# A four-block graph network: the last layer norm's pass on ScalarE in place of VectorE

### Which function is being tuned?

```python
def _layernorm(x, axis=-1, eps=1e-05):
    m = jnp.mean(x, axis=axis, keepdims=True)
    v = jnp.var(x, axis=axis, keepdims=True)
    return (x - m) / jnp.sqrt(v + eps)

x = _layernorm(x + _L0_gnn_ref(x, adj), axis=-1)                 # tanh/artanh scaled aggregation
x = _layernorm(x + _L1_gnn_ref(x, adj, nodemask, ...), axis=-1)  # five steps of a gated recurrent unit
x = _layernorm(x + _L2_gnn_ref(x, adj, W, b), axis=-1)           # degree-normalised aggregation
x = _layernorm(x + _L3_gnn_ref(x, adj, ...), axis=-1)            # relu(conv) on a normed input
return x
```

### What was edited?

The pass that scales and shifts the last norm's tile `v4` is taken out of VectorE's slot and done by ScalarE's helper `apply`, between its third norm's pass and its tanh. Scale, shift, slots and semaphores stay as they are.

```diff
@@ ScalarE
                 for q, g in due(b, t, POST_X3, -1):
                     ge(act, ln3_ready, G * q + g + 1)
                     apply(res, res, ln3, g, x3_ready)
+                for q, g in due(b, t, POST_OUT, -1):
+                    ge(act, ln4_ready, G * q + g + 1)
+                    apply(v4, v4, ln4, g, out_ready)
                 for p in due_batch(b, t, PRE_BALL, 1):
@@ VectorE
                 for p in due_batch(b, t, PRE_LN, 1):
                     ln_dve(dve, st1, ln1, ln1_step, LN_STEPS, p, st1_done, x1_ready)
-                for q, g in due(b, t, POST_OUT, -1):
-                    ge(dve, ln4_ready, G * q + g + 1)
-                    for c in range(C):
-                        last = dve.tensor_scalar(v4[:, g, c], v4[:, g, c], col(ln4[:, RSTD], g, c),
-                                                 col(ln4[:, SHIFT], g, c), ALU.mult, ALU.add)
-                    last.then_inc(out_ready, 1)
                 for p, g in due(b, t, PRE_DEG, 1):
```

### Where does the old version spend its time?

One profiled execution on the slowest core, in us unless ns is written; L12 is line 12 of the kernel. 1 busy time (PEld: TensorE's weight loads), 2 busy tenths in 40 slices (PEclk: granted clock), 3 DMA queues, 4 the chain that ended last, 5 costly groups with the idle time before them and its releaser, 6 DMA issues.

```text
span 1129.3 us, 21335 instructions
## 1 busy us (share of the span) xinstructions
PE 984.9 (87%) x6252; PEld 603.3 (53%) x6252; DVE 893.9 (79%) x2390; ACT 895.6 (79%) x2001; POOL 782.8 (69%) x875
## 2 busy tenths in 40 slices
PE   3379979998999899998999899998999899999454
PEld 2334535565655475465655475465656475556353
DVE  3537588878899888998899888997899888876644
ACT  4498859987999789987999799987999798867332
POOL 3476748768797777877787777877697775854341
PEclk9679999999999999999999999998999999999667
DMA  4033233322524351332423241332423231432001
GB/s 114 19 102 86 51 83 116 82 45 48 159 50 94 57 131 58 93 71 51 150 58 83 56 130 58 93 75 45 151 67 76 57 86 38 105 67 63 28 20 38
DMA packets 204340, 86.18 MB, mean 76 GB/s; under 512 B 140624, under 2 KB 191952, under 8 KB 204240
## 3 DMA queue, kind: packets, MB, share of 16 engines
q1 hardware_dynamic: 204240, 85.10, 30.6%
HBM read 17.90 MB, written 8.39 MB: 23 GB/s over the span
## 4 chain that ended last, share of the span: by engine, by line
PE 44%; DVE 19%; POOL 13%; ACT 12%; issue 10%; SPq 1%; DMA 0%; DVEq 0%; POOLq 0%; ACTq 0%
POOL d_s L451 3%; PE p_n L955 3%; PE p_r L959 3%; PE p_agg L976 3%; PE p_n L956 3%; PE p_r L955 3%; PE p_n L959 3%; PE p_r L956 3%; PE p_a L1027 3%; DVE p_z L740 2%; PE p_b L1037 2%; PE p_z L959 2%; PE p_z L956 2%; PE p_z L955 2%; PE p_b L1038 2%
## 5 line engine op out<-in xcount | busy, mean ns | idle before, releaser
L516 POOL TENSOR_TENSOR hs_st<-h_st,hs_st 128x512 f16<-128x512 f32 x128 | 148.7, 1162 | 108.6 <-ACT hs_st L612 107.8
L451 POOL TENSOR_TENSOR d_s<-h_st,c_s 128x512 f32<-128x512 f32 x128 | 163.1, 1274 | 59.4 <-ACT c_s L626 59.4
L726 DVE SCALAR_TENSOR_TENSOR p_n<-p_n,bias_hn,r_s 128x512 f32<-128x512 f32 x160 | 120.6, 753 | 104.5 <-ACT r_s L560 99.5
L607 ACT ACTIVATE p_z<-p_z,bias_rz,down 128x512 f32<-128x512 f32 x160 | 119.7, 748 | 43.1 <-PE p_z L959 42.7
L560 ACT ACTIVATE r_s<-p_r,bias_rz,down 128x512 f32<-128x512 f32 x160 | 123.8, 774 | 9.9 <-PE p_r L959 6.7
L553 ACT ACTIVATE res<-res,ln 128x128 f32<-128x128 f32 x256 | 104.8, 484 | 26.8 <-POOL ln L472 16.6
L626 ACT ACTIVATE c_s<-p_n,bi,down 128x512 f32<-128x512 f32 x160 | 122.9, 768 | 0.0
L740 DVE TENSOR_TENSOR p_z<-p_z,d_s 128x512 f32<-128x512 f32 x160 | 110.4, 690 | 13.3 <-POOL d_s L451 13.3
L612 ACT ACTIVATE hs_st<-h_st 128x512 f16<-128x512 f32 x128 | 80.1, 626 | 48.1 <-DVE h_st L744 47.2
L751 DVE TENSOR_TENSOR agg_lo<-p_agg,agg_hi 128x512 f16<-128x512 f32 x160 | 108.8, 680 | 8.5 <-ACT agg_hi L564 8.5
L744 DVE TENSOR_TENSOR h_st<-p_z,c_s 128x512 f32<-128x512 f32 x160 | 110.6, 691 | 5.5
(11 more groups left out here) (209 smaller groups left out, 3037.5 us busy)
## 6 DMA issues: line engine op xcount, KB each, us to landing
x_in<-in_x_dram SPq DMA_DIRECT2D x32, 256.0 KB, 3.0
adj_in<-in_adj_dram SPq DMA_DIRECT2D x32, 256.0 KB, 3.0
adjT_mid<-adjT_pre SPq DMA_DIRECT2D x32, 256.0 KB, 3.1
x_post<-x_pre SPq DMA_DIRECT2D x32, 256.0 KB, 2.5
adjT_post<-adjT_mid SPq DMA_DIRECT2D x32, 256.0 KB, 2.8
out_dram<-v SPq DMA_DIRECT2D x32, 256.0 KB, 2.3
n_st<-hs_st SPq DMA_TRANSPOSE x128, 3.1
res<-in_L_gnn_weight_dram SPq DMA_DIRECT2D x1, 320.0 KB, 5.3
```

Source lines behind the costliest of these rows:

```text
L451: pool.tensor_tensor(d_s[:, u % 2], h_old[:, u % G], c_s[:, u % 2], ALU.subtract).then_inc(d_ready, 1)
L516: pool.tensor_tensor(hs_st[:, u % G, 1], h_st[:, u % G], hs_st[:, u % G, 0], ALU.subtract)\
L607: act.activation(p_zg[t % 2][:, :], p_zg[t % 2][:, :], ACT.Sigmoid, bias=bias_rz[:, 1:2], scale=down[:, 1:2]).then_inc(z_ready, 1)
L726: dve.scalar_tensor_tensor(out=p_n[t % 2][:, :], in0=p_n[t % 2][:, :], scalar=bias_hn[:, 0:1], in1=r_s[:, t % 2], op0=ALU.add, op1=ALU.mul ...
```

### How long did it take before?

| what | value |
|---|---|
| time, median of 3 runs | 1131.5 us (1129.36 to 1132.46) |
| the profiled execution: its own time, its span | 1131.11 us, 1129.3 us |
| TensorE matmul busy | 984.9 us (87%) |
| VectorE busy | 893.9 us (79%) |
| ScalarE busy | 895.6 us (79%) |
| GpSimd busy | 782.8 us (69%) |
| candidate product on VectorE (L726), 160 of them, mean of one | 753 ns |
| last norm's pass on VectorE (L860), 128 of them, min/median/max | 329/340/1307 ns |
| the same kind of pass on ScalarE (L553, res), 256 of them, mean of one | 484 ns |

### What did the forecast say?

ScalarE was taken to set the pace in slots 5 to 8. Five batches at about 3.0 us (15 us) plus 1.6 at the end made 16.6 us; less a little for hidden waits, 1147 us, range 1136 to 1156.

### Faster or slower?

Slower: a run takes 2.3% more time than it did.

The changed kernel took 1156.57 us (median of 4 runs, 1156.32 to 1156.94), and the kernel before 1131.08 us beside it: a ratio of 1.0226, with a 95% interval of 1.0209 to 1.0244, so 25.5 us slower. The profiled execution took 1156.45 us, with a span of 1154.7.

The account below looks back on a forecast made before the run.

Parts of the forecast that it names:

- waits that might hide a part: Elsewhere in the loop, a wait may hide part of ScalarE's backlog, so a little comes off the 16.6 us sum.
- About 3.0 us per batch remain.: Slots 5 to 9: ScalarE gets 6.1 us more, absorbs 1.1 in idle time, and TensorE's slack takes 2.0.
- The idle time of 1.1 us: ScalarE's empty queue between the sigmoids of slots 8 and 9, 0.45 + 0.31 + 0.35 us, absorbs part of the passes.
- The stall was expected in slot 9: Slot 9's sigmoid comes about 5.0 us later, against 2.0 us of slack before TensorE's candidate matmuls.
- In five batches: 15 us.: Output passes meet a full pipeline of recurrent and preparing work in five batches, about 3.0 us each: 15 us.
- At the end 1.6 us more.: Last batch's sixteen passes stand alone: VectorE did them in 4.82 us, ScalarE needs 6.4, so 1.6 us more.
- What VectorE gains: Slot 6's candidate product cost TensorE 1.85 us; relief is worth little, as slot 7's sigmoid follows ScalarE's full queue.
- The strongest way to the other side: TensorE sets the loop, ScalarE's backlog stays in slack; 1.1 us back in six batches: 1126 us; faster by over 0.3%: 0.05.
- Price of a pass: Four Identity passes on ScalarE take 1.63 us a slot, about 1.5 before the next instruction; 0.4 us each at the end.

### Why the prediction's mechanism held and its sum fell short

The forecast was 1147 us with a range of 1136 to 1156; the kernel took 1156.57, so direction and engine were right and the size was too small. The terms came to 16.6 us, a little of which was taken off for waits that might hide a part; measured were 25.5.

**Main cause.** A batch runs in 20 slots, each with one recurrent step, and the changed passes fall in slots 5 to 8 of it. In slots 5 to 8 ScalarE has next to no idle time, and four more passes there (1.54 us a slot) push the recurrent sigmoid back, behind it the candidate product on VectorE, and behind that TensorE. This queue makes 15.8 of the 25.5 us. Shown: with extra passes of the same size on ScalarE and VectorE's work unchanged, the kernel took 1147.85 us against 1131.1; with two passes instead of four it took 1133.15, the time of before within its interval; and with TensorE's stalls filled by repeated matmuls, which holds its clock up, slots 5 to 12 grew by 2.7 to 2.9 us in each full batch, 15.8 in all. The second cause is TensorE's clock, below.

**"About 3.0 us per batch remain."** This term was near: 5.0 us later at the sigmoid of slot 9, less 2.0 of slack. With the clock held up, that sigmoid came 4.5 us later in the batch that was read (6.6 us late in slot 5, 11.1 in slot 9), and 1.8 of it were made good by slot 12. In the changed kernel itself it came 6.4 us later, with nothing absorbed, as the clock was low in slot 7. The idle time of 1.1 us that the term used was read over one slot, but 0.45 of it lie ahead of that slot's first sigmoid; over all of slots 5 to 8 ScalarE stood idle for 0.17 + 0.06 + 0.53 + 0.67 = 1.4 us, so the misreading cost little. The stall was expected in slot 9, however, and came in slots 6 and 7 (0.62 and 3.84 us): ahead of slot 9 no idle TensorE is seen.

**"In five batches: 15 us."** It was six: the last batch, without preparing work beside it, lost 2.0 us as well. The sum in slots 5 to 12 with the clock held up, 15.8 us, still lies close to the 15, in part by luck: one batch more at a little less each.

**"At the end 1.6 us more."** The sixteen passes did take 6.26 us in place of 4.82, but the stretch behind the last sigmoid is 80.7 us in both kernels. The last batch went from its second norm's first pass to its third's in 22.4 us in place of 23.5, with VectorE rid of the passes of the batch before. That this is the cause is not shown: the stretch behind the last sigmoid took 77.7 to 81.1 us in the other kernels that do all the passes, and the clock changes in it too.

**The step that failed: TensorE's clock has no term in the sum.** The delay was priced as if TensorE went on at full speed behind it. The changed kernel stood for 3.84 us at one place and then ran on at the lower of the two levels, 1.2 GHz: a mean of 0.54 of full speed over slot 7, with matmuls of 0.63 us instead of 0.38. A change that leaves TensorE's work alone made it 11 us busier. Where the clock stayed up in slot 7, slots 5 to 12 of a full batch grew by 2.7 to 2.9 us; at a mean of 0.74 of full speed they grew by 3.7 to 4.2, and at 0.54 by 4.8 or 4.9. Four batches of the changed kernel had such a slot 7, which makes 20.9 us in place of 15.8. Over the whole kernel, with the stalls filled by repeated matmuls, the changed kernel took 1146.10 us and the kernel before 1126.84, so about 6.2 of the 25.5 us depend on the clock (the intervals of these times leave some 3 us either way). The Trainium skill, page "TensorE: Matmul & The Clock Gate", Part 1, "The HAM clock gate", states that TensorE's clock is gated to half when the engine has lately been idle. The trace agrees on the halving: the three candidate matmuls behind the stall start 0.40 and 0.43 us apart, and 0.22 at full clock. The traces also show that equal stalls need not end alike. Ahead of slot 13's candidate matmuls in the second batch TensorE stood for 3.36 us before the change and 3.38 after it, with the lower clock only after the second; and of five stalls of 3.84 us in slot 7 of the changed kernel, one left the clock up.

**What VectorE gains.** That it is worth little held where ScalarE is not late: with the passes on neither engine, the recurrent part ran 3.7 us shorter. In company with a late ScalarE the relief did harm, and the prediction had no term for that. Adding the passes on ScalarE cost 16.8 us, and then taking them off VectorE cost the other 8.7. Without VectorE's passes the product of slot 6 went early, and TensorE's idle time of about 4.5 us moved into one stall (0.62 + 3.84) where it had been in two (1.94 + 2.54). With one long stall the clock fell in slot 7 in four of five full batches, with two shorter ones in two of five. At full clock slots 5 to 12 lost the same 2.7 us either way, so in these slots the harm (2.6 us) came by the clock alone. Another 2.8 us lie behind the last sigmoid, where the changed kernel also has ScalarE's slower last passes; the rest is not isolated.

**The strongest way to the other side**, that ScalarE's backlog stays in its slack (1126 us), was wrong at four passes a slot, and nearly right at two (1133.15 us): the slack of about 3 us a batch exists, and is used up once.

**Price of a pass.** The rows of the same kind of pass on ScalarE gave it rightly: 484 ns before, and 6.26 us for sixteen in a row after, so about 0.4 us each. The Trainium skill, page "ScalarE: Activation LUTs", section "What ACT_TABLE_LOAD costs", gives 280 ns and 0.833 ns for each element with one pointer operand and 93 ns for a second, so an estimate of 480 ns by that page, with 93 of them overlapping the next. The trace agrees, with 484 ns alone and 1.53 us from the first of four to what follows.

**What stays open.** Of 25.5 us, 15.8 are the queue's in slots 5 to 12 and about 6.2 go with the clock. The remaining 3.5 us also stand between the two kernels with filled stalls. In their traces 3.2 us come between slot 12 of one batch and slot 5 of the next, where the filled kernel before gained time and the filled changed one hardly did; no run isolates the cause.

### What carries over to other kernels?

Work moved to an engine costs by what stands behind it in that engine's queue: sixteen passes a batch cost 6 us in all where they stood ahead of a wait (1136.13 us), and 23 us in the same slots between the waited-for tile and the sigmoid that the loop hangs on (1154.16 us). Add up the queue's waits between the new work and the next thing that the loop needs, not the engine's idle share: 79% busy is one number for both places. When a delay opens a stall on TensorE, price the stall and also what runs behind it at the lower clock. Here two shorter stalls kept the clock up more often than one long one (three of five batches against one of five). A split of the work, two passes on each engine, cost nothing that can be told (1133.15 us).

### What did the runs show of the hardware?

Less work made TensorE slower: the kernel with the passes on both engines, which has strictly more to do than the changed one, was 8.7 us faster. Repeating matmuls that are not needed, inside stalls, made the kernel before 0.4% faster (1126.84 us against 1130.69 beside it) and the changed one 10.5 us faster. The time also went with the clock where the work was the same: the kernel with two passes on each engine took 1126.04 to 1127.72 us in three runs with a mean granted clock of 0.960 or 0.961, and 1133.59 to 1135.22 in five with 0.951 to 0.953.
